# Graph layer with a sorted mixture of experts: plain fp32 aggregation matmuls, and three weight buffers instead of two

## What was changed

Two things. First, the aggregation runs as one fp32 matmul where three fp32r matmuls stood; `xn_hi`, `xn_lo`, `adjT_hi` and `adjT_lo` go. Its result is split straight from PSUM: ScalarE writes `agg_hi`, VectorE writes `agg_lo`, ScalarE then copies `agg` (before: ScalarE copied `agg`, VectorE wrote `agg_hi` and `agg_lo` from it). Second, `w1_in`, `w2_in` and `b2_in` have three buffers, block n uses n % 3, and the blocks of a chunk with the same n % 3 take one contiguous third of its sorted rows. The buffers of the sorted rows themselves (`xb`, `bT`) stay two.

```diff
+WEIGHT_RING = 3
...
+    def shares(self, c):
+        _, _, n0, nb = self.chunks[c]
+        starts = [0]
+        for r in range(WEIGHT_RING):
+            starts.append(starts[-1] + len([n for n in range(n0, n0 + nb) if n % WEIGHT_RING == r]))
+        return starts
+
     def row_of(self, n):
...
+        c = self.chunk_of[n]
+        n0 = self.chunks[c][2]
+        r = n % WEIGHT_RING
+        return n0 + self.shares(c)[r] + len([m for m in range(n0, n) if m % WEIGHT_RING == r])
...
     def first_weights_after(self, n):
-        k = n + 2
+        k = n + WEIGHT_RING
...
-                if n >= 2:
-                    sp.wait_ge(S["bH"], n - 1)
-                sp.dma_start(w1_in[:, n % 2, :, :, :]...
+                if n >= WEIGHT_RING:
+                    sp.wait_ge(S["bH"], n - WEIGHT_RING + 1)
+                sp.dma_start(w1_in[:, n % WEIGHT_RING, :, :, :]...
...
                 def copy_agg(c):
                     act.wait_ge(S["agg"], K(n, c))
+                    act.activation(agg_hi[:, c, :], X[c][:, :], ACT.Copy).then_inc(S["agg_hi"], 1)
+
+                    act.wait_ge(S["agg_lo"], K(n, c))
                     act.activation(agg[:, c, :], X[c][:, :], ACT.Copy).then_inc(S["agg_sb"], 1)
...
-                    act.activation(adjT_hi[:, :, :].rearrange("p b n -> p (b n)"), X[0][:, :], ACT.Copy).then_inc(S["adj_hi"], 1)
+                    act.activation(adjT[:, :, :].rearrange("p b n -> p (b n)"), X[0][:, :], ACT.Copy).then_inc(S["adj_sb"], 1)
...
-                    act.activation(xn_hi[:, :, :], xn[:, :, :], ACT.Copy).then_inc(S["xn_hi"], 1)
...
-                    dve.tensor_tensor(adjT_lo[:, :, :].rearrange("p b n -> p (b n)"), X[0][:, :],
-                                      adjT_hi[:, :, :].rearrange("p b n -> p (b n)").bitcast(F32), ALU.subtract).then_inc(S["adj_lo"], 1)
...
-                    dve.tensor_tensor(xn_lo[:, :, :], xn[:, :, :], xn_hi[:, :, :].bitcast(F32), ALU.subtract).then_inc(S["xn_lo"], 1)
...
                     for c in range(KC):
-                        dve.wait_ge(S["agg_sb"], K(n, c))
...
-                        dve.tensor_copy(agg_hi[:, c, :], agg[:, c, :]).then_inc(S["agg_hi"], 1)
                         dve.wait_ge(S["agg_hi"], K(n, c))
-                        dve.tensor_tensor(agg_lo[:, c, :], agg[:, c, :], agg_hi[:, c, :].bitcast(F32), ALU.subtract).then_inc(S["agg_lo"], 1)
+                        dve.tensor_tensor(agg_lo[:, c, :], X[c][:, :], agg_hi[:, c, :].bitcast(F32), ALU.subtract).then_inc(S["agg_lo"], 1)
                         if c == 0 and n + 1 < NG:
                             row_stats(n + 1)
...
                     for b in range(GB):
-                        mm = three(X[c][:, b * N:(b + 1) * N], xn_hi[:, b, cs], xn_lo[:, b, cs], adjT_hi[:, b, :], adjT_lo[:, b, :], True, True)
+                        mm = pe.matmul(X[c][:, b * N:(b + 1) * N], xn[:, b, cs], adjT[:, b, :], start=True, stop=True, skip_group_check=True)
...
                 def gram_rows(c):
                     if c == 0:
                         pe.wait_ge(S["agg_lo"], K(n, KC - 1))
+                        pe.wait_ge(S["agg_sb"], K(n, 0))
...
                     else:
+                        pe.wait_ge(S["agg_sb"], K(n, 1))
```

More of the change, by code:

```diff
@@ L88, in __init__ @@
         assert [g for i in sorted(self.combine) for g in self.combine[i]] == list(range(NG))
-    def row_of(self, n):
[L93 to L104, removed]
+    def shares(self, c):
[4 more added lines that the diff above has]
+        return starts
+    def row_of(self, n):
+        c = self.chunk_of[n]
+        n0 = self.chunks[c][2]
+        r = n % WEIGHT_RING
+        return n0 + self.shares(c)[r] + len([m for m in range(n0, n) if m % WEIGHT_RING == r])
     def at(self, table, it):
@@ L139, in first_weights @@
         return [m for m in range(self.blocks) if self.avail[self.chunk_of[m]] == it
-                and (m < 2 or self.it_of[m - 2] < it)]
+                and (m < WEIGHT_RING or self.it_of[m - WEIGHT_RING] < it)]
     def first_weights_after(self, n):
-        k = n + 2
+        k = n + WEIGHT_RING
         return k if k < self.blocks and self.avail[self.chunk_of[k]] <= self.it_of[n] else None
@@ L156, in second_weights @@
         return [m for m in range(self.blocks) if self.avail[self.chunk_of[m]] == it
-                and (m < 2 or self.out_in(m - 2) < it)]
+                and (m < WEIGHT_RING or self.out_in(m - WEIGHT_RING) < it)]
     def second_weights_after(self, n):
-        k = n + 2
+        k = n + WEIGHT_RING
         return k if k < self.blocks and self.avail[self.chunk_of[k]] <= self.out_in(n) else None
@@ L235, in gnn_moe_kernel @@
         quad = xn[:, :, :].rearrange("p b d -> p (b d)").rearrange("p (k t) -> p k t", k=KC)
-        xn_hi, xn_lo = sb("xn_hi", [P, GB, D], F32R), sb("xn_lo", [P, GB, D], F32R)
-        adjT_hi, adjT_lo = sb("adjT_hi", [P, GB, N], F32R), sb("adjT_lo", [P, GB, N], F32R)
+        adjT = sb("adjT", [P, GB, N])
         agg = sb("agg", [P, KC, T])
@@ L263, in gnn_moe_kernel @@
         gelu_hi, gelu_lo = sb("gelu_hi", [P, 2, KC, BS], F32R), sb("gelu_lo", [P, 2, KC, BS], F32R)
-        w1_in, w2_in = sb("w1_in", [P, 2, 2, KC, D], F32R), sb("w2_in", [P, 2, 2, KC, D], F32R)
-        b2_in = sb("b2_in", [P, 2, D])
+        w1_in, w2_in = sb("w1_in", [P, WEIGHT_RING, 2, KC, D], F32R), sb("w2_in", [P, WEIGHT_RING, 2, KC, D], F32R)
+        b2_in = sb("b2_in", [P, WEIGHT_RING, D])
         b1_of = sb("b1_of", [P, KC, NBLK])
@@ L319, in gnn_moe_kernel @@
                      "res_out", "norm_out", "stg0", "stg1", "stg2", "sc0", "sc1", "sc2", "rows0", "rows1",
-                     "w1_0", "w1_1", "w2_0", "w2_1", "b2_0", "b2_1", "b2_row", "ys0", "ys1", "res0", "res1",
+                     "w1_0", "w1_1", "w1_2", "w2_0", "w2_1", "w2_2", "b2_0", "b2_1", "b2_2", "b2_row", "ys0", "ys1", "res0", "res1",
                      "yg0", "yg1", "yg2", "yg3", "out0", "out1"]:
@@ L325, in gnn_moe_kernel @@
             sem(name)
-        for name in ["rb", "adj_hi", "silu", "act_hi", "xn_hi", "xT_sb", "agg_sb", "gelu", "gelu_hi", "bT_hi", "tanh",
+        for name in ["rb", "adj_sb", "silu", "act_hi", "xT_sb", "agg_hi", "agg_sb", "gelu", "gelu_hi", "bT_hi", "tanh",
                      "W_hi", "W1T_a"]:
@@ L329, in gnn_moe_kernel @@
         for name in ["ones", "cols", "gram", "W_lo", "W1T_v", "epsI", "diag", "x2", "st1", "ag1", "ve1", "st2n", "ag2", "ve2", "updown", "res",
-                     "xn", "xn2", "y", "act_lo", "adj_lo", "xn_lo", "agg_hi", "agg_lo", "P", "ms1", "ms2",
+                     "xn", "xn2", "y", "act_lo", "agg_lo", "P", "ms1", "ms2",
                      "lg", "ra", "rc", "gelu_lo", "bT_lo", "yb", "part", "part2", "sum"]:
@@ L337, in gnn_moe_kernel @@
         RA, RA_GAP = 13, 11
-        RC, RC_SLOT = 31, 20
+        RC, RC_SLOT = 29 + WEIGHT_RING, 20
         SMALL = 16 * 6
@@ L396, in know @@
                 c = plan.chunk_of[n]
-                if n < plan.chunks[c][2] + 2:
+                if n < plan.chunks[c][2] + WEIGHT_RING:
                     sp.wait_ge(S["rc"], RC * (c + 1))
@@ L405, in load_first @@
                 e, new = known[n]
-                if n >= 2:
-                    sp.wait_ge(S["bH"], n - 1)
-                sp.dma_start(w1_in[:, n % 2, :, :, :].rearrange("p s k f -> p (s k f)").bitcast(F32).unsqueeze(1),
-                             w1_dram[bass.ds(e, 1), :, :].rearrange("e p f -> p e f"), cond=new).then_inc(S[f"w1_{n % 2}"], 16)
+                if n >= WEIGHT_RING:
+                    sp.wait_ge(S["bH"], n - WEIGHT_RING + 1)
+                sp.dma_start(w1_in[:, n % WEIGHT_RING, :, :, :].rearrange("p s k f -> p (s k f)").bitcast(F32).unsqueeze(1),
+                             w1_dram[bass.ds(e, 1), :, :].rearrange("e p f -> p e f"), cond=new).then_inc(S[f"w1_{n % WEIGHT_RING}"], 16)
             def load_second(n):
@@ L413, in load_second @@
                 e, new = known[n]
[L414 to L417, removed]
+                if n >= WEIGHT_RING:
+                    sp.wait_ge(S["bY"], n - WEIGHT_RING + 1)
+                sp.dma_start(w2_in[:, n % WEIGHT_RING, :, :, :].rearrange("p s k f -> p (s k f)").bitcast(F32).unsqueeze(1),
+                             w2_dram[bass.ds(e, 1), :, :].rearrange("e p f -> p e f"), cond=new).then_inc(S[f"w2_{n % WEIGHT_RING}"], 16)
             def load_bias(n):
@@ L421, in load_bias @@
                 e, new = known[n]
[L422 to L425, removed]
+                if n >= WEIGHT_RING:
+                    sp.wait_ge(S["yb"], n - WEIGHT_RING + 1)
+                sp.dma_start(b2_in[:, n % WEIGHT_RING, :].unsqueeze(1),
+                             b2_dram[bass.ds(e, 1), :, :].rearrange("e p f -> p e f"), cond=new).then_inc(S[f"b2_{n % WEIGHT_RING}"], 16)
             def store_block(n):
@@ L816, in block_out @@
                 dve.wait_ge(S["bY"], n + 1)
-                dve.wait_ge(S[f"b2_{n % 2}"], 16 * uses(n, 2))
```

(42 more changed lines are left out.)

## The program it belongs to

```python
def _L0_gnn_ref(x, adjacency, epsilon, W1, b1, rms_weight, W2, b2):
    neighbor_sum = jnp.einsum('bnm,bmd->bnd', adjacency, x)
    agg = epsilon * x + neighbor_sum
    h = jnp.einsum('bnd,dh->bnh', agg, W1) + b1
    h = jax.nn.silu(_rmsnorm(h, rms_weight))
    return jnp.einsum('bnh,hd->bnd', h, W2) + b2
...
def _moe(tokens, router_w, w1, b1, w2, b2):
    logits = tokens @ router_w.T
    probs = jax.nn.softmax(logits, axis=-1)
    rw, re = jax.lax.top_k(probs, 2)
    rw = rw / jnp.maximum(rw.sum(-1, keepdims=True), 1e-12)
    combine = jnp.zeros((N, E)).at[jnp.arange(N)[:, None], re].set(rw)
    out = tokens
    for e in range(8):
        h = jax.nn.gelu(tokens @ w1[e] + b1[e], approximate=False)
        out = out + combine[:, e:e + 1] * (h @ w2[e] + b2[e])
    return out
...
x = x + gnn(_layernorm(x))
x = x + moe(_layernorm(x))
```

## The kernel as it stood

| | |
|---|---|
| median of 3 runs | 2040.68 us (2038.07 to 2040.87) |
| profiled execution: its time, its span | 2041.02 us, 2039.3 us |
| TensorE matmuls (PE) busy | 1746.8 us (86%) |
| VectorE (DVE) busy | 1385.0 us (68%) |
| ScalarE (ACT) busy | 900.2 us (44%) |
| 150 to 1700 us: granted TensorE clock, DMA share | 0.95 to 0.98, 0.37 to 0.54 |
| 1700 to 2039 us: PE busy, granted clock, DMA share | 200.90 us, 0.80, 0.78 |
| 150 to 1700 us: PE idle until `agg_lo` (L1126), ahead of `gram_rows` | 35.9 us, 23 times, longest 3.8 us |
| 150 to 1700 us: PE idle until `y` (L1021) | 20.4 us, 23 times |

### Profiler output for the unedited kernel

How to read it: one execution, slowest core, us unless ns; L and a number is a source line. 1 busy time by engine, 2 the same in 40 slices (tenths; PEclk the granted TensorE clock), 3 DMA queues, 4 the chain that set the end, 5 groups by cost and what they waited for, 6 DMA issues and landing times. The chain is left out here.

```text
span 2039.3 us, 34882 instructions
## 1 busy us (share of the span) xinstructions
PE 1746.8 (86%) x12007; PEld 1585.7 (78%) x12007; DVE 1385.0 (68%) x3047; ACT 900.2 (44%) x1489; POOL 752.2 (37%) x689
## 2 busy tenths in 40 slices
PE   5989898879999999999889999899999996478860
PEld 4767777768998888888878888888888886467760
DVE  3777677766777767777777777787777776265453
ACT  1444343335554545554444555444455553244430
POOL 1221121661111652333476222266422237472246
PEclk7998999999999999999999999999999998698995
DMA  5343523344333556444566544555644467698886
GB/s 194 108 172 135 174 90 103 131 146 151 112 135 126 180 174 196 161 130 152 192 231 211 161 136 139 174 173 205 224 148 151 135 215 268 212 295 263 274 289 193
DMA packets 233488, 359.77 MB, mean 176 GB/s; under 512 B 20528, under 2 KB 185312, under 8 KB 233184
## 3 DMA queue, kind: packets, MB, share of 16 engines
q1 hardware_dynamic: 208496, 290.37, 43.1%
q0 software_dynamic: 24576, 67.14, 9.9%
q10 hardware_dynamic: 240, 0.03, 0.0%
HBM read 344.88 MB, written 154.14 MB: 245 GB/s over the span
## 5 line engine op out<-in xcount | busy, mean ns | idle before, releaser
L614 POOL DMA_INDIRECT late<-ys,slot x256 | 261.1, 1020 | 193.5 <-issue 88.1
L1209 PE MATMUL O<-W_hi,act_hi 128*128 128x256 f32 x1024 | 305.8, 299 | 13.8 <-DVE act_lo L1026 13.4
L600 POOL DMA_INDIRECT xs<-late,slot x256 | 259.1, 1012 | 126.5 <-issue 74.1
L1210 PE MATMUL O<-W_lo,act_hi 128*128 128x256 f32 x1024 | 292.5, 286 | 0.0
L1211 PE MATMUL O<-W_hi,act_lo 128*128 128x256 f32 x1024 | 292.1, 285 | 0.0
L774 ACT ACTIVATE gelu<-F,b_of 128x256 f32<-128x256 f32 x340 | 142.9, 471 | 333.5 <-PE F L1211 302.1
L1026 DVE TENSOR_TENSOR act_lo<-y,act_hi 128x512 fp32r<-128x512 f32 x256 | 189.2, 739 | 132.3 <-ACT act_hi L709 130.2
L1144 DVE TENSOR_TENSOR gelu_lo<-gelu,gelu_hi 128x512 fp32r<-128x512 f32 x170 | 117.4, 691 | 202.9 <-ACT gelu_hi L779 202.7
L1209 PE MATMUL F<-bT_hi,w_in 128*128 128x256 f32 x680 | 216.8, 319 | 42.9 <-DMA w_in<-w1d 42.2
L703 ACT ACTIVATE y<-y,cols 128x512 f32<-128x512 f32 x256 | 184.0, 719 | 149.5 <-DVE y L1021 148.7
L1209 PE MATMUL A<-agg_hi,W_hi 128*128 128x512 f32 x512 | 218.0, 426 | 27.5 <-DVE y L1021 26.0
(11 more groups left out here) (173 smaller groups left out, 4346.8 us busy)
## 6 DMA issues: line engine op xcount, KB each, us to landing
w_in<-w1d SPq DMA_DIRECT2D x170, 512.0 KB
w_in<-w2d SPq DMA_DIRECT2D x170, 512.0 KB
xb<-xs SPq DMA_DIRECT2D x170, 256.0 KB, 3.6
ys<-late SPq DMA_DIRECT2D x170, 256.0 KB, 3.6
b_in<-b2d SPq DMA_DIRECT2D x170, 128.0 KB
x_in<-in_x_dram SPq DMA_DIRECT2D x32, 512.0 KB, 5.6
xn2d<-xn SPq DMA_DIRECT2D x32, 512.0 KB, 3.1
x2d<-x SPq DMA_DIRECT2D x32, 512.0 KB, 3.4
```

The source lines that it names most:

```text
L600: pool.indirect_dma_start(xs_dram[c % 2], bass.IndirectOffsetOnAxis(ap=slot[:, c % 3, t, k:k + 1], axis=0), xst[:, g % 3, b, :], None).the ...
L614: pool.indirect_dma_start(yg[:, u % 4, k, :], None, ys_dram[c % 2], bass.IndirectOffsetOnAxis(ap=slot[:, c % 3, (g - g0) * GB + b, k:k + 1 ...
L1209: pe.matmul(dst, hi, m_hi, start=start, stop=False, skip_group_check=True)
L1210: pe.matmul(dst, hi, m_lo, start=False, stop=False, skip_group_check=True)
```

## Forecast, written ahead of the run

The prediction took TensorE to set the pace up to about 1700 us. Its savings, 22 + 25 + 5 + 20 = 72 us, less a few given back to other waits, led to 1972 us, between 1938 and 2005 us.

## Timing with the edit

New time over old: 0.9725, so faster.

The changed kernel took 1984.94 us (median of four runs, 1976.13 to 1989.21) against 2040.16 us before, a ratio of 0.9725 with a 95% interval from 0.9691 to 0.976: 55 us less.

What follows compares the result with a forecast made beforehand.

Steps and rivals of the forecast that it cites:

- the shorter matmuls: Aggregation on TensorE: eight fp32 matmuls replace 24 fp32r ones, saving 0.7 us a group, 22 us in 32 groups.
- the split: Stall ahead of the gram rows: two casts move from VectorE to ScalarE, 1.0 us from each of about 25 stalls, 25 us.
- the other passes: VectorE no longer makes the low parts of xn and the adjacency: some 5 us off the waits for y.
- the third buffer: Tail: weight loads start one block earlier, against 42.2 us of TensorE waits for w1; half taken, 20 us.
- Whatever leaves TensorE's queue is time: Up to about 1700 us TensorE, busy 8 or 9 tenths, sets the pace, so work removed or a stall is time.
- the DMA engines were nearly full in the tail: Part of the opposing case of 2050 us: additional weight loads lengthen the tail by 10 us; slower given 0.03.

## Afterwards

### Why the sum of the prediction was right, and its four terms were not

The change was forecast at 1972 us (1938 to 2005) and took 1984.94 us, a ratio of 0.9725: the direction and the range held. The four terms did not. For the shorter matmuls, the split, the other passes and the third buffer it had 22, 25, 5 and 20 us; measured were about 0, 35, 36 and -11 us. That two terms too small stood against two that were not there is luck.

**The main cause.** The gain is VectorE's and ScalarE's work leaving the chain that every group's iteration waits for, not TensorE's shorter aggregation. With two weight buffers and the whole of the aggregation's change, the kernel took 1973.97 us. Putting the passes over xn and the adjacency back as dead work (1.21 and 0.69 us a group on VectorE, 1.06 us on ScalarE) gave 2011.01 us. Putting the old split of the aggregated rows back (two casts on VectorE) gave 2010.25 us. With both back, and only the matmuls replaced, it took 2045.35 us against 2041.50 us of the kernel before on that chip. So the passes are worth 35 to 37 us and the split 34 to 36 us, whichever is taken first, and the two add up.

**Whatever leaves TensorE's queue is time, and so the fp32 matmuls bring 22 us: wrong.** This is the step on which the prediction rested: TensorE busy 8 or 9 tenths was read as TensorE setting the pace. Its saving was even larger than forecast, 0.81 us instead of 1.29 us in each of 64 places, 31 us. By themselves the new matmuls changed nothing (ratio 1.0016, 0.9989 to 1.0042). TensorE came to the gram rows sooner and waited there for `agg_lo`, 54.8 us instead of 39.5 us. It also ran slower there: in 12 of 32 groups, instead of 5, gram rows ran at the lower level of the clock (70 matmuls 0.43 us apart, instead of 27, where 0.23 us is usual; 9 us by estimate), and nine of these 12 stood behind stalls of over 2 us. A busy share of 86% also holds time in which the engine is busy because its clock is low; between kernels with the same matmuls it differed by 38 us (1733.5 us with the new matmuls alone, 1695.6 us with the aggregation's change, three buffers and the rows requested first).

The Trainium skill, "TensorE: Matmul & The Clock Gate", section "What's actually happening", says that the throttled clock is the default and that activity releases it; the slow matmuls behind the stalls agree.

**The split takes 1.0 us from each of about 25 stalls, 25 us: right in its mechanism, too small.** The casts went where they were said to go. The split is worth 34 to 36 us. Of that 28 us are the wait for `agg_lo`, 58.7 us with the old split and 30.7 us with the new one, with nothing else changed. Gram rows at the lower clock are a further share: 68 of these matmuls with the old split and 33 with the new one, each 0.20 us longer, an estimate of 7 us. The prediction had no term for it. Comparing only before and after would show 9 us (39.5 and 30.8 us), since the rest of the change had pushed the stall up.

**VectorE's other passes, some 5 us from the waits for `y`: too small by a factor of seven.** That wait is 26.0 us with the passes put back and 20.6 us without them, the 5 us of the prediction, but it is not all that they hold up. They are worth 35 to 37 us. TensorE's wait for `xT`, 16.6 us in 31 places of 0.5 us, went to under 1 us, since `xn_hi` no longer stands ahead of that copy on ScalarE.

**The third buffer, 20 us: wrong in sign.** With two buffers the kernel took 1973.97 us, about 11 us less than with three. In the tail the waits for `w1` (42.2 us) went to zero, but the DMA share from the last group on was 0.77 before and is 0.80 now, and those for sorted rows took their place; from the last group's `diag` to the end are 397.8 us before and 398.7 us after. At the chunks' starts the third block's weights stood ahead of the next rows in SyncE's one queue of requests: at the first chunk the rows were asked for at 427.73 us instead of 423.06 us, TensorE waited 4.34 us for them where with two buffers it had no wait, and that iteration took 63.3 us instead of 55.2 us. With the rows requested ahead of the third block's weights, 1974.57 us were measured. That the DMA engines were nearly full in the tail was named in the prediction; the wait of a chunk's third block for its rows, where no wait stood with two buffers, was not.

The Trainium skill, "DMA: Bandwidth & Descriptors", section "Queues, rings and completion order", says that each DMA engine consumes descriptors in ring order. No run here shows a cost of that: from the request of the rows to TensorE's first work on them are 5.1 us behind three sets of weights and 5.2 us behind two, and the time was lost ahead of the request.

**What was given back.** In nearly every group the earlier `act_lo` now runs into GpSimd's addition of `b2`: VectorE was busy with `act_lo` for 231.9 us instead of 189.2 us, and 33 of 256 took over 1.5 us instead of 7. With nearly all of that addition left out, the kernel took 1938.79 us, 46 us less. It isn't settled how much of that is the collision and how much GpSimd's shorter work, nor what leaving it out would have given in the kernel before.

**What stays open.** The shorter matmuls were measured alone only with the old split and the passes in place; whether they bring something once the stall behind them is shorter was not run. The 37 us of the passes are not fully resolved: with them back, 16 us more are waits for `xT`, some 5 us for `y` and 5 us for `xn_lo`, 9 us fewer are waits for `act_lo` and 6 us fewer for rows, and the same TensorE instructions are 25 us longer busy. What share of the 25 us is the clock was not tested by itself.

### What to carry to other kernels

An engine at 86% need not set the pace: if its queue stops at one place in every iteration for a result of another engine, then work taken from it ahead of that place may only lengthen the stall, and on TensorE the stall can cost once more through the clock. Price such a change by what leaves the chain up to that place, on whichever engine, and measure a part by taking it out of the finished kernel, since before against after hides what the other parts pushed into the same wait. A deeper ring of large loads needs a look at the order in its queue: what is requested early can stand ahead of what is needed first.

### What the runs showed of the hardware

- An fp32 matmul with 128 columns costs less than the three fp32r matmuls of a split product: 0.81 us against 1.29 us for four products, 0.20 and 0.32 us each.
- TensorE at the lower level of its clock after stalls inside dense work: behind a stall of 2.71 us the next matmuls of 512 columns started 0.43 us apart instead of 0.23 us, and took 0.63 us instead of 0.39 us. In eight kernels of 32 groups each, 36 of the 49 gram rows behind a stall of over 2 us had this, and 13 of the other 207, one of them behind no stall at all; so the length of this one stall does not decide alone.
- A VectorE subtraction of two SBUF tiles took 2.43 us instead of 0.69 us and ended 0.55 us after a GpSimd addition of 2.38 us that it had begun under; the scaling just before it, with one operand in PSUM, overlapped the same addition and kept its 0.74 us. The Trainium skill, "SBUF — State Buffer", section "Who interferes with whom", says that a VectorE instruction with two SBUF inputs contends with a GpSimd one that reads SBUF, and one with at most one SBUF input, outside the 2-port modes, does not. The trace agrees in both.
